# Unit-matrix products into an unread score bank, placed in front of TensorE's waits from the last joins to the first expert layer

**Profile.** One profiled execution on the slowest core, in us unless ns is written; L12 is line 12 of the kernel. 1 busy time (PEld: TensorE's weight loads), 2 busy tenths in 40 slices (PEclk: granted clock), 3 DMA queues, 4 the chain that ended last, 5 costly groups with the idle time before them and its releaser, 6 DMA issues.

```text
span 1207.6 us, 29912 instructions
## 1 busy us (share of the span) xinstructions
PE 1071.7 (89%) x12366; PEld 493.1 (41%) x12366; DVE 874.8 (72%) x2062; ACT 708.2 (59%) x792; POOL 154.7 (13%) x260
## 2 busy tenths in 40 slices
PE   4676998999999999999999999999999998513797
PEld 2342342332333333434554555455565442412354
DVE  5878457377878888898888888798888860577431
ACT  0005648787767877667866778677776789100011
POOL 3005243212111111000001000000001000101322
PEclk9887899999999999999999999999999999655899
DMA  4141267511111000114222200111111000294694
GB/s 168 31 128 46 79 115 115 136 41 45 32 45 46 16 15 2 50 31 126 61 66 76 91 14 19 58 37 29 29 34 53 13 16 2 91 346 86 208 344 117
DMA packets 85079, 92.30 MB, mean 76 GB/s; under 512 B 20448, under 2 KB 77472, under 8 KB 84944
## 3 DMA queue, kind: packets, MB, share of 16 engines
q1 hardware_dynamic: 78568, 81.35, 23.9%
q10 hardware_dynamic: 4584, 6.88, 1.9%
q0 software_dynamic: 1792, 2.16, 1.0%
HBM read 74.73 MB, written 15.63 MB: 75 GB/s over the span
## 4 chain that ended last, share of the span: by engine, by line
PE 80%; DVE 12%; issue 4%; ACT 3%; POOL 1%; another core or an unknown queue 0%; DMA 0%; SPq 0%; DVEq 0%; ACTq 0%
PE po L1596 24%; PE g L1684 16%; PE scores L1572 14%; PE scores L1576 6%; PE g L1669 3%; PE g L1790 2%; ACT probs L1049 2%; PE g L1766 2%; PE g L1642 2%; PE g L1633 2%; PE g L1659 1%; PE g L1675 1%; POOL probs L978 1%; PE g L1663 1%; PE g L1697 1%
## 5 line engine op out<-in xcount | busy, mean ns | idle before, releaser
L1049 ACT ACTIVATE probs<-scores 128x1024 f32<-128x1024 f32 (+2 forms) x736 | 676.8, 967 | 297.7 <-PE scores L1576 160.8
L1293 DVE TENSOR_REDUCE mx<-g 128x1 f32<-128x400 f32 (+1 forms) x1024 | 527.2, 568 | 73.9 <-PE g L1684 63.4
L1684 PE MATMUL g<-cross_region,even_region 96*32 96x400 bf16 (+1 forms) x4096 | 308.3, 336 | 0.2
L1572 PE MATMUL scores<-even_region,cross_region 99*32 99x512 bf16 (+1 forms) x3264 | 253.4, 380 | 4.4 <-ACT probs L1049 4.4
L1596 PE MATMUL po<-probs,cross_region 128*32 128x512 f32 (+1 forms) x1664 | 224.0, 594 | 0.8 <-ACT probs L1049 0.8
L1684 PEld LDWEIGHTS g<-cross_region,even_region 96*32 96x32 bf16 x4096 | 121.4, 95 | 177.0 <-DVE mx L1293 76.1
L1596 PE MATMUL po<-probs,self_region 128*32 128x512 f32 (+3 forms) x1280 | 154.6, 558 | 10.4 <-POOL probs L978 9.9
L1572 PEld LDWEIGHTS scores<-even_region,cross_region 99*32 99x32 bf16 (+1 forms) x3264 | 98.6, 97 | 102.0 <-issue 46.8
L1576 PE MATMUL scores<-self_region 36*128 36x512 bf16 (+3 forms) x640 | 107.1, 363 | 7.5 <-ACT probs L1049 7.1
L946 POOL TENSOR_TENSOR rstd<-mv,half 128x1 f32<-128x1 f32 x48 | 27.2, 566 | 588.8 <-DVE mv L1134 588.5
L978 POOL TENSOR_SCALAR_AFFINE_SELECT probs<-probs 128x256 f32<-128x256 f32 x128 | 62.9, 498 | 263.1 <-ACT probs L1049 262.3
(11 more groups left out here) (262 smaller groups left out, 864.4 us busy)
## 6 DMA issues: line engine op xcount, KB each, us to landing
cross_region<-in_w SPq DMA_DIRECT2D x16, 1024.0 KB, 12.6
even_region<-xq_d SPq DMA_DIRECT2D x192, 64.0 KB, 2.3
self_region<-in_w ACTq DMA_DIRECT2D x6, 1024.0 KB, 9.0
self_region<-in_w SPq DMA_DIRECT2D x6, 1024.0 KB, 14.2
cross_region<-xk_d SPq DMA_DIRECT2D x24, 200.1 KB, 9.8
xb<-in_x SPq DMA_DIRECT2D x32, 128.0 KB, 2.9
xb<-x_d SPq DMA_DIRECT2D x32, 128.0 KB, 2.7
probs<-in_w SPq DMA_DIRECT2D x4, 1024.0 KB, 12.3
```

Source lines behind the costliest of these rows:

```text
L1049: act.activation(probs[0:rows, s % 4, :, off:], ps[s % 2][0:rows, :, off:], ACT.Exp, scale=LSCALE if QUADS[n][0] == "self" else 1.0).then_ ...
L1293: dve.reduce_max(mx[:, k % 2, b, h, c:c + 1], g[:, 0:n_keys], AX_X).then_inc(g_free, 1)
L1572: mm = pe.matmul(ps[s % 2][c:c + n_keys, a, :], k_cross[0:NS * DH + 3, h, i * P + c:i * P + c + n_keys], rhs, start=True, stop=True)
L1684: mm = pe.matmul(g[q:q + 32, 0:n_keys], q_max[k % 2][0:NS * DH, h, b * P + q:b * P + q + 32], k_cross[0:NS * DH, 4 * (k % 4) + h, start:st ...
```

**Old kernel.**

| | us |
|---|---|
| runs, median (lowest, highest) | 1201.57 (1198.57, 1204.05) |
| the profiled execution, device time | 1209.31 |
| its span, first to last instruction | 1207.6 |
| mean granted TensorE clock, share of full | 0.940 |
| TensorE busy / VectorE busy, of the span | 1071.7 / 874.8 |

**Task.**

```
x = x + self_attention(layernorm(x))            # 16 heads, causal, scores from Pluecker lines
x = x + cross_attention(layernorm(x), ctx)      # 16 heads, 1601 keys, output bias xbo
x = x + experts(layernorm(x))                   # below

# experts: 16 of them, each takes the 64 rows (CAP) that it likes best
logits = gate_query @ x.T / exp(log_temp)       # 16 x 2048
t = logits
for _ in range(6):                              # Sinkhorn
    t = t - logsumexp(t, over experts); t = t - logsumexp(t, over rows)     # in the written axes
gates, idx = top_k(exp(t), 64)                  # per expert
h = gelu(x[idx] @ w1 + b1)                      # 64 x 1024 per expert
out[idx] += gates * (h @ w2 + b2)               # scatter-add
```

**Modification.** A helper `keep_busy(n)` issues n products of the unit matrix (stationary, 128 x 128 float32) with `xbo_sb` (moving, 128 x 256 float32) into the score bank `ps[0]`. They wait for nothing and signal nothing. Groups of them stand in TensorE's stream in front of the semaphore waits of the tail, 3 behind each of the last four `out_proj`, then 6, 1, 3, five times 5, 2, 25, 15, 2, 12 and 2: 105 products, 210 instructions with as many weight loads. Nothing else is changed on any engine.

```diff
+            def keep_busy(n):
+                for _ in range(n):
+                    pe.matmul(ps[0][:, 0, 0:D], ident[:, :], xbo_sb[:, :], start=True, stop=True)
...
                 mm.then_inc(g_full, 1)
+                if kind == "out_proj" and where[step] > where["pv", len(QUADS) - 1]:
+                    keep_busy(3)
+
+            keep_busy(6)
             g = tail_bank(pe, "col_turn")
...
+            keep_busy(1)
             g = tail_bank(pe, "col_back")
...
             for it in range(SINK_ITERS):
+                keep_busy(5 if it else 3)
                 g = tail_bank(pe, ("col_sum", it))
...
+            keep_busy(2)
             g = tail_bank(pe, "aff")
...
+            keep_busy(25)
             g = tail_bank(pe, "best_t")
...
+            keep_busy(15)
             g = tail_bank(pe, "limit")
...
+            keep_busy(2)
             g = tail_bank(pe, "sums")
...
+            keep_busy(12)
             g = tail_bank(pe, "tops")
...
+            keep_busy(2)
             pe.wait_ge(exp_done, 2 * len(QUADS))
             for i in range(4):
                 pair_sum(i)
```

**Estimate beforehand.** VectorE was taken to bound last gate to first expert product, TensorE's latencies exposed at half clock. Terms -1.3 + 0.5 - 3.2 - 1.0 = -5.0 us gave 1204.3 profiled, carried to 1196.6; range 1192.5 to 1202.

**Outcome.** New time over old: 0.9935, so faster.

| | before | changed |
|---|---|---|
| runs, median (lowest to highest), four each, us | 1202.03 (1198.57 to 1204.05) | 1193.7 (1192.1 to 1195.93) |
| ratio of times, 95% interval | | 0.9935 [0.9907, 0.9963] |
| the profiled execution, device time / span | 1209.31 / 1207.6 | 1195.93 / 1194.2 |
| mean granted TensorE clock | 0.940 | 0.969 |
| TensorE busy / VectorE busy, of the span | 1071.7 / 874.8 | 1110.4 / 874.8 |

The change is worth 8.3 us, 0.65% (by the interval 0.37% to 0.93%); the prediction had called up to 0.5% no change. TensorE works 38.7 us more, VectorE to a tenth of a microsecond the same, and the kernel ends earlier.

What follows compares the result with a forecast made beforehand.

Steps and rivals of the forecast that it cites:

- rival 1: Behind the first expert product: the clock stays up for the third and second pairs' products too, -2.5 us, 1194.1; chance 0.18.
- within 0.5%: Whole kernel: time between 1195.6 and 1207.6 us, not told from no change; chance 0.58, faster 0.32, slower 0.10.
- added product at full clock: Price of each added product of two instructions: 0.48 us at full clock, 0.55 the upper end; 0.85 at half clock.
- last joins, to the last gate's end: Last joins: a delay on `out_proj` 1 given back, then later steps faster at full clock; -1.3 us, bounds +1 and -2.
- the six and the three: Groups between the joins and the first `col_sum`: may start at low clock and outlast their waits; +0.5 us, bounds 0 and 1.2.
- router, `col_turn` to the first mark: Router: its products run at full instead of half clock; -3.2 us, bounds 1.5 and 4 saved.
- first mark to the first expert product: Marks and `expert_in`: faster `pair_sum` and transposes, limited by VectorE's marks and the gathers; -1.0 us, bounds -0.3 and -1.7.
- behind it: Eight pairs of experts behind the first expert product: no added product there, the whole only shifts; 0 us.
- rival 4: Added products: weight loads do not overlap, 0.86 us per added product, +25 us, 1227; chance 0.04.
- half of which stands on the chain: Joins, `x_turn` 2 and its gate: 0.66 + 0.87 to 0.41 + 0.52 us, half counted beside VectorE, -0.3 us.
- rival 2: Behind the first expert layer: an unnamed 2.22 us wait grows by what was gained, 1201, no change; chance 0.20.
- Rival 3: Joins and router: added products run but the clock stays at half, groups overrun by 30 us, 1231; chance 0.06.

Runs made afterwards that it cites:

- narrow: Changed kernel with the same groups and counts, but 16 moving columns instead of 256 in each added product; ratio to the kernel before 1.0005.
- unchanged profile: The kernel before run and profiled a second time, no edit, as a control; ratio 1.0006, median 1203.44 us.
- double: Changed kernel with every group of added products twice as long; ratio to the kernel before 1.0216.
- joins_only: Changed kernel with only the groups of 3 behind the last four `out_proj`, all others removed; ratio to the kernel before 0.9975.
- router_only: Changed kernel without the joins' groups of 3, all other groups kept; ratio to the kernel before 0.9975.
- late_only: Changed kernel with only the last two groups, 12 before `tops` and 2 before the marks; ratio to the kernel before 0.9991.
- after_again: The changed kernel run and profiled again, no edit; ratio to the kernel before 0.9937.
- after_pair: The changed kernel run once more, on one chip beside `filled_pair`; 1193.46 us, ratio to the kernel before 0.9928.
- ahead: Changed kernel without the group behind `out_proj` 0, with two products each before the last tile's first `o_turn` and `a_turn`; ratio to the kernel before 0.9939.
- filled_pair: As `ahead`, with groups lengthened (10 for 6, 28 for 25, 17 for 15, 14 for 12), beside `after_pair`; 1193.91 us, ratio to the kernel before 0.9936.

**Why the prediction came out as it did.**

The forecast was 1196.6, the range 1192.5 to 1202; 1193.7 lies inside it, 2.9 below the forecast and just outside the forecast's own range of 1193.9 to 1199.5. It is closer to rival 1's 1194.1, but that is luck: what rival 1 counted on did not happen (below). The likeliest class was "within 0.5%", at 0.58; by its own bound the result is on the faster side, which had 0.32. The mechanism was right: the clock, and through it the latency of each TensorE product on the chain (`narrow` takes just that away). The sum was too small: -5.0, where the traces show -6.95, against the unchanged profile. By its terms:

| term | predicted | measured (unchanged to changed) |
|---|---|---|
| added product at full clock | 0.48 | 0.43 (0.216 per instruction, x50) |
| last joins, to the last gate's end | -1.3 | 26.13 to 23.94: -2.2 |
| the six and the three | +0.5 | the six, to `col_turn`: 4.78 to 4.79; the three end 0.18 before `col_sum` is due: 0 |
| router, `col_turn` to the first mark | -3.2 | 56.20 to 52.72: -3.5 |
| first mark to the first expert product | -1.0 | 5.33 to 3.82: -1.5 |
| behind it | 0 | 80.44 to 80.66: +0.2 |

Three lines of the kernel before that the points on the joins and on the marks need, beside the earlier trace rows, and one of `double`:

```profile
1048.52 0.66 PE L1633 MATMUL g<-ident,xn 128*128 128x128 f32 x2 [0.78 <-DVE xn L1176]
1048.97 1.82 PE L1697 MATMUL g<-gate_sb,xn_t 128*128 128x16 f32 x8
...
1114.85 1.15 PE L1797 MATMUL scores<-attn_t,late_region 128*128 128x256 f32 x2
```

```profile
1144.32 0.41 PE L1768 MATMUL g<-ident,self_region 128*128 128x128 f32 x2 [0.43 <-DMA self_region<-xn_d,idx_gather]
```

- **The price** was taken a tenth too high, because the three starts were worked out from an `out_proj` that begins behind a wait (1032.52 in the earlier trace rows). Its second instruction starts 0.29 us after the first there, and only the two that follow are 0.216 apart. With 0.43 every group of the router fits. The Trainium skill's rule, "TensorE: Matmul & The Clock Gate", Part 3, "What overlaps and what doesn't", would have each load wait for the product before it, as all use the same rows. Starts 0.216 us apart, with loads of 0.19 and products of 0.38 (median), leave no room for that. In the changed kernel's trace float32 instructions with loads of this size start 0.11 apart at 128 columns (L1651) and 0.43 at 512 (L1648), both at full clock, so the distance goes by the columns, with nothing added for the load. The measurement disagrees with the rule, and rival 4 falls with it.
- **The joins: the first mis-sized term.** `out_proj` 1 was pushed by about a microsecond and given it back, and `out_proj` 3 gained its 0.95, as worked out. Wrong was "half of which stands on the chain", -0.3 for `x_turn` 2 and its gate. Behind `out_proj` 3, 1.2 went. The steps there, `x_turn` 2, `gate` 1, `x_turn` 3, `gate` 2 and `gate` 3, alternate with VectorE's copies of their results and its normalisation of the last block, and in the changed kernel both `x_turn` and the last gate wait for VectorE. So nearly the whole of what the clock gives them stands on the chain. The prediction had counted one pair of these five steps, and half of that. It left out `x_turn` 3 and the two gates behind it, the first two lines above. `joins_only` shows the whole term alone: -2.1 at the last gate.
- **The six.** They did run at half clock for the most part (4.52 us), but ended 0.41 before `col_turn` was due. With the six, an overrun appears only where the joins' groups are missing, and it is 0.2 (`router_only`).
- **The router.** -3.5 for -3.2, with the steps near the price they were given: `col_sum` 0.37 for 0.58, `best_t` 0.27 for 0.40, `cand_b` 0.62 for 1.03. The clock was up again at `col_turn` (0.27 us for 0.37), so none of them ran at half clock.
- **Marks to experts: the second mis-sized term.** -1.5, and `late_only` shows the same 1.5 by itself. The four marks now span 2.7 us (1109.72 to 1112.45), where they spanned 4.2 in the kernel before (1111.81 in the earlier trace rows to 1116.00, the end of the third line above). VectorE writes the third mark only when TensorE has read the first, so the time between them shrank too, which the prediction had excluded. The gathers were rightly named as the limit (3.1 us to landing in the earlier trace rows, 2.9 after, the median of two), but they left room for 1.5 before they bound. The second `expert_in` now starts behind an idle time of 0.54 us. The row names VectorE's copy of the one before, but the code makes it wait for its gather and for a bank used three steps back. It is the gather: its last landing is recorded at 1113.07 us and the product starts at 1113.20, the same 0.13 to 0.14 behind the landing as in `after_again`, `after_pair` and `late_only`; in the unchanged kernel the rows lay there 1.0 us before they were taken. In `double` the row names it (the last line above).
- **Rivals 1 and 2** were both priced from rows of one execution that no other profile repeats (5.33 in the earlier trace rows, 2.22 in the earlier trace rows). What lies behind only shifts, as the forecast had it: 80.44 us in the unchanged kernel and 80.66 in the changed one. **Rival 3** is what `narrow` looks like in its clock; the added products as they are do raise it.
- **Carried to the median.** The step from the profiled execution to the median held for the reason given: what was peculiar to that execution lay behind the changed stretch. In the medians the change is worth 7.8 to 8.3 us, in the traces 6.9 to 7.3 (three profiles of the changed kernel against the unchanged one). What lies between the two isn't located. The control's median alone lies 2.1 us from that of the same kernel on the same chip (1203.44 for 1201.35), so it may be nothing.

**What to carry to other kernels.**

Where a stage is a chain of small steps between TensorE and a busier engine, read the granted clock of that stage before anything else. At 0.50 each small product here took half again to nearly twice its time at full clock (0.40 for 0.27, 0.58 for 0.37, 2.05 for 1.10), and products that nobody reads, put ahead of the waits, can buy that back. Size each group to end a little before its wait at the clock it will really meet: too long stands on the chain in full (`double`, +30 us), too short lets the clock fall again (`ahead`). Before a row becomes the price of a rival, look for it in a second profile of the same kernel.

**What was not expected of the hardware.**

- Two streams that kept TensorE about equally busy got different clocks. In `narrow`, 238 instructions in the router's 65 us, 53.11 us of it busy, with 16 columns moved in the added ones, ran at 0.50 throughout; in the changed kernel 241 instructions in 61.33 us, 52.23 us of it busy, with 256 columns in the added ones, ran at 0.97.
- In the profiles, most of the spread from run to run comes from ahead of the change. In the three profiles of the changed kernel the last `pv` product starts at 1026.19, 1028.27 and 1029.47 us, and what follows it takes 165.57, 165.93 and 166.01; over all profiles here, of kernels that are alike up to there, it starts between 1023.68 and 1029.64. The granted clock differs between them early on (100 to 250 us: 0.92 and 0.88 in the two lines below, the kernel before first, then `after_pair`), but it does not sort them: `filled_pair` has 0.92 and starts at 1026.92, the kernel before 0.92 and 1024.73. What sets the start isn't shown.

```profile
100.00:250.00 150.00, 135.58 (x1004) 50.53 (x1004) 88.52 (x232) 99.57 (x129) 50.54 (x83) 0.92 0.52 107
...
100.00:250.00 150.00, 137.59 (x974) 50.67 (x970) 87.62 (x231) 97.26 (x127) 50.19 (x85) 0.88 0.52 104
```

- One execution of the kernel before took 10 us more than its repeat, all behind the first expert product (90.43 for 80.44 us), with part of its products at half clock (0.92 in the mean from 1117.14 to 1137.38, where the repeat has 1.00 from 1116.10 to 1128.00). What started that isn't shown.
